# Projecting the third quarter of the keys inside the loop at step 6 instead of among the first tiles

## What was changed

The third quarter leaves the list of first tiles, where its two halves used banks 4 and 5 (`S0`), and joins the table of later projections: its two halves run back to back at the end of step 6, in a pair of banks that they take in turn with the maximum tiles. ScalarE's two evictions move with them. The test `odd_early` and the values' last part stand one tile earlier. The signal `k2_half` is gone, and the first scores wait on other events for banks 4 and 5.

```diff
--- before.py
+++ after.py
@@ -100,7 +100,7 @@
 OUT_AT = {KB * (st + 1) + (2 if st == STAGES - 2 else 1): st for st in range(STAGES - 1)}
 
 
-LATER = {9: ("k", 3), 16: ("v", 0), 23: ("v", 1)}
+LATER = {6: ("k", 2), 9: ("k", 3), 16: ("v", 0), 23: ("v", 1)}
 
 
 
@@ -218,7 +218,7 @@
 
     def key_banks(self, n):
 
-        return S0 if n in (1, 2) and not self.loop else self.pair("k", n)
+        return S0 if n == 1 and not self.loop else self.pair("k", n)
 
     def score_bank(self, u, jj):
         return (QB if u >= LAST_STEPS and u % 2 == 0 and not self.loop else S0) + jj
@@ -371,7 +371,7 @@
 
         names = """rows_of_one rows_begun rows_copied x_loaded x_second index_loaded wk_loaded wq_loaded wv_loaded w_loaded wo_loaded late_loaded const_ready ident_ready ones_ready
             bias_loaded first_masks bias_ready xnT_ready xnT_evac q_ready q0_hi q0_taken q0_mid q0_cut q_taken q_hi q_rested q_mid q_cut dve_pre xn_ready
-            ctx_half k_half k2_half edge_ready edge_cleared edges_again first_row uneven early_summed odd_ready odd_summed odd_counted fast_ready seen_ready seen_summed more_ready pad_ready pad_spread pad_copied
+            ctx_half k_half  edge_ready edge_cleared edges_again first_row uneven early_summed odd_ready odd_summed odd_counted fast_ready seen_ready seen_summed more_ready pad_ready pad_spread pad_copied
             xbo_ready at_ready at_half o_ready x1_taken n2_ready n3_ready turned turn_taken
             proj_ready v_taken tanh_ready rope_read rope_ready gated_ready att_ready att_done ret_ready
             sq_ready y_ready var_ready root_ready side_ready side_taken neg_max exp_ready w_ready pair_ready pair_read
@@ -761,7 +761,7 @@
                     mm.then_inc(c["k_ready"], 1)
 
             def keys(c, n):
-                if c.loop or n in (0, 3):
+                if c.loop or n != 1:
                     take_pair(c, "k", n)
                 for h in range(2):
                     keys_half(c, n, h)
@@ -881,9 +881,9 @@
                 elif c.loop:
                     pe.wait_ge(*c.at("v_evac", NVP))
                 elif jj == 0:
-                    pe.wait_ge(s["k2_half"], 1)
+                    pe.wait_ge(s["xnT_evac"], NB)
                 else:
-                    pe.wait_ge(*c.key("k_taken", 2))
+                    pe.wait_ge(s["q_taken"], 3)
                 out = bank[:, c.score_bank(u, jj), :]
                 for hh in range(2):
                     h = G * g + 2 * jj + hh
@@ -1243,15 +1243,12 @@
 
             odd_late()
             max_tile(only, 4)
-            keys_half(only, 2, 0)
+            odd_early()
             max_tile(only, 5)
-            odd_early()
+            values(only, 3)
             max_tile(only, 6)
-            values(only, 3)
             max_tile(only, 7)
             odd_sums()
-            pe.wait_ge(s["q_taken"], 3)
-            keys_half(only, 2, 1)
             max_tile(only, 8)
             first_rows()
             max_tile(only, 9)
@@ -1349,8 +1346,6 @@
                 ins = act.activation(k_full[:, n % 2, h * HC:(h + 1) * HC], bank[:, c.key_banks(n) + h, 0:HC], ACT.Identity, bias=bk[:, f:f + 1])
                 if h:
                     ins.then_inc(c["k_taken"], 1)
-                elif n == 2 and not c.loop:
-                    ins.then_inc(s["k2_half"], 1)
 
             def keys_out(c, n):
                 for h in range(2):
@@ -1540,13 +1535,11 @@
                 act.activation(unread[:, t * EARLY:t * EARLY + n], mask_all[:, t, 0:n], ACT.Copy, accum_out=early_sums[:, t:t + 1]).then_inc(s["early_summed"], 1)
             queries_out(2)
             queries_out(3)
-            keys_half_out(only, 2, 0)
             values_out(only, 3)
             act.wait_ge(s["odd_summed"], 1)
             act.activation(odd_row[:, 0:ODD_SUMS], bank[0:1, OB, 0:ODD_SUMS], ACT.Copy, accum_out=any_odd[:, :]).then_inc(s["odd_counted"], 1)
             act.wait_ge(s["odd_counted"], 1)
             act.activation(all_fast[:, :], any_odd[:, :], ACT.Relu, scale=-1.0, bias=limit[:, :]).then_inc(s["fast_ready"], 1)
-            keys_half_out(only, 2, 1)
             act.wait_ge(s["rows_begun"], 1)
             act.copy(qstack[MROW:KROWS, 0:2, 0, :], bank[MROW:KROWS, XB, :].rearrange("p (h q) -> p h q", h=2)).then_inc(only["mrows_ready"], 1)
             act.wait_ge(*only.at("rows_turned", 1))
@@ -1659,7 +1652,6 @@
 
             def start_again():
 
-                dve.wait_ge(*only.key("k_taken", 2))
                 dve.wait_ge(*only.key("k_cut", 1))
                 dve.wait_ge(s["q_cut"], 3)
                 dve.wait_ge(*only.at("v_evac", NVP))
```

## The computation

```python
def _L0_xattn_ref(query, key, value, mask, w_q, b_q, w_k, b_k, w_v, b_v, w_o, b_o):
    q = _split_heads(query @ w_q.T + b_q)
    k = _split_heads(key @ w_k.T + b_k)
    v = _split_heads(value @ w_v.T + b_v)
    scale = 1.0 / jnp.sqrt(jnp.asarray(D_K, q.dtype))
    scores = jnp.einsum('bhqd,bhkd->bhqk', q, k) * scale
    scores = jnp.where(mask, jnp.asarray(-jnp.inf, scores.dtype), scores)
    weights = jax.nn.softmax(scores, axis=-1)
    attn = jnp.einsum('bhqk,bhkd->bhqd', weights, v)
    ...
x = x + _L0_xattn_ref(_layernorm(x, axis=-1), ctx_1024, ctx_1024, mask_1x1xSxS2_bk1, ...)
x = x + _L0_attn_ref(_layernorm(x, axis=-1), ...)
x = x + _L0_ffn_ref(_layernorm(x, axis=-1), ...)
```

## Baseline

| quantity | value |
|---|---|
| measured time, median of 3 | 222.93 us (221.44 to 223.75) |
| profiled execution, its own time | 221.62 us |
| its span in the trace | 219.7 us |
| TensorE matmuls (PE) busy | 207.4 us, 94% |
| VectorE (DVE) busy | 142.1 us, 65% |
| ScalarE (ACT) busy | 108.4 us, 49% |
| GpSimd (POOL) busy | 45.0 us, 20% |
| granted TensorE clock | full in every slice |
| one tile's maximum on VectorE (L1724), mean of 64 | 1088 ns |
| chain that ended last: PE / DVE / DMA / SP queue / ACT / issue | 74 / 10 / 5 / 3 / 3 / 3% |

### Its profile

The page is one execution under the profiler, slowest core; times in us unless marked ns, Lnnn a source line. Parts: engine busy times, 40 slices in busy tenths (PEclk is TensorE's granted clock), DMA queues, the critical chain, the costliest instruction groups (busy, mean ns, idle before and its releaser), DMA issues.

```text
span 219.7 us, 5772 instructions
## 1 busy us (share of the span) xinstructions
PE 207.4 (94%) x2386; PEld 125.7 (57%) x2386; DVE 142.1 (65%) x283; ACT 108.4 (49%) x231; POOL 45.0 (20%) x56
## 2 busy tenths in 40 slices
PE   8899998889979999999999999999999998999992
PEld 8466654445447666666666553645758854645341
DVE  3483579997495584989896261774653626594783
ACT  2134767577665685979789770334143241101000
POOL 8307786920540220000000010000030103010000
PEclk9999999999999999999999999999999999999999
DMA  5869864379639800280000000000000000000100
GB/s 172 276 193 279 268 184 117 89 198 224 251 94 214 195 4 3 88 297 10 4 4 3 0 3 0 0 4 0 0 0 3 0 1 0 0 24 0 31 27 28
DMA packets 15792, 18.06 MB, mean 82 GB/s; under 512 B 2640, under 2 KB 14864, under 8 KB 15760
## 3 DMA queue, kind: packets, MB, share of 16 engines
q1 hardware_dynamic: 14464, 17.28, 28.0%
q10 hardware_dynamic: 1296, 0.34, 0.8%
HBM read 9.79 MB, written 0.52 MB: 47 GB/s over the span
## 4 chain that ended last, share of the span: by engine, by line
PE 74%; DVE 10%; DMA 5%; SPq 3%; ACT 3%; issue 3%; POOL 1%; DVEq 0%
PE bank L815 10%; PE bank L1126 10%; PE bank L910 10%; PE bank L892 10%; PE bank L998 8%; DVE cneg L1724 4%; PE bank L772 4%; PE bank L758 4%; PE bank L1106 3%; PE bank L960 3%; DMA ctxT<-in_ctxT 3%; PE bank L1067 2%; PE bank L980 2%; DMA qstack<-xbo 2%; ACT prob L1410 1%
## 5 line engine op out<-in xcount | busy, mean ns | idle before, releaser
L1724 DVE TENSOR_REDUCE cneg<-bank 128x1 f32<-128x896 f32 x64 | 67.5, 1088 | 22.3 <-PE bank L815 22.3
L1410 ACT ACTIVATE prob<-bank 128x512 f32<-128x512 f32 x112 | 64.4, 600 | 13.8 <-PE bank L892 12.3
L892 PE MATMUL bank<-qstack,kstack 100*32 100x256 bf16 x896 | 43.3, 273 | 0.5 <-ACT qstack L1551 0.2
L815 PE MATMUL bank<-kstack,qstack 97*32 97x448 bf16 x512 | 36.4, 354 | 2.3 <-DVE cneg L1724 1.5
L910 PE MATMUL bank<-prob,vals 128*32 128x256 f32 x448 | 34.5, 381 | 0.0
L892 PEld LDWEIGHTS bank<-qstack,kstack 100*32 100x32 bf16 x896 | 23.7, 96 | 18.5 <-ACT prob L1410 2.5
L573 POOL TENSOR_TENSOR nw<-nw,halves 128x2 f32<-128x2 f32 (+1 forms) x10 | 8.2, 823 | 118.0 <-DVE nw L1607 91.6
L998 PE MATMUL bank<-w_late,xnT 128*128 128x512 f32 x48 | 23.5, 605 | 0.1
L815 PEld LDWEIGHTS bank<-kstack,qstack 97*32 97x32 bf16 x512 | 12.1, 95 | 9.9 <-DVE cneg L1724 5.6
L1948 DVE SCALAR_TENSOR_TENSOR x_in<-bank,nwts,x_in 128x256 f32<-128x256 f32 x32 | 15.5, 484 | 2.0 <-PE bank L1126 0.7
L1126 PE MATMUL bank<-ctxT,xnT 128*128 128x512 f32 x30 | 16.0, 614 | 0.0
(11 more groups left out here) (158 smaller groups left out, 254.7 us busy)
## 6 DMA issues: line engine op xcount, KB each, us to landing
kstack<-kpart SPq DMA_DIRECT2D x21, 224.0 KB
w_late<-in_w_ret SPq DMA_DIRECT2D x1, 1536.0 KB
mask_all<-in_mask SPq DMA_DIRECT2D x2, 512.0 KB, 4.9
ctxT<-in_w_exp SPq DMA_DIRECT2D x1, 1024.0 KB
kpart<-in_w_exp SPq DMA_DIRECT2D x1, 1024.0 KB
ctxT<-in_ctxT SPq DMA_DIRECT2D x2, 448.0 KB, 6.1
ctxT<-in_ctxT SPq DMA_DIRECT2D x1, 896.0 KB, 8.2
qstack<-acc SPq DMA_DIRECT2D x12, 64.0 KB, 3.6
```

Of the source, the lines that this page charges most:

```text
L815: mm = pe.matmul(out[j4:j4 + COLS, :], qstack[0:MROW + 1, h, b, qt * P + j4:qt * P + j4 + COLS], kstack[0:MROW + 1, b, h, half_ * HC:(half ...
L892: mm = pe.matmul(out[j4:j4 + COLS, hh * NQ:(hh + 1) * NQ], kstack[0:KROWS, b, h, kt * P + j4:kt * P + j4 + COLS], qstack[0:KROWS, h, b, :] ...
L1410: act.activation(prob[:, n % PROBS, :], bank[:, c.score_bank(u, jj), :], ACT.Exp).then_inc(c["prob_ready"], 1)
L1724: dve.tensor_reduce(cneg[:, st % 2, i:i + 1], bank[:, pair:pair + 2, 0:HC], AXXY, ALU.max, negate=True).then_inc(c["max_read"], 1)
```

## Forecast, written ahead of the run

TensorE was taken to bound both places, with VectorE taking over ahead of the loop. 222.9 us less 2.5 gained there, plus 3.3 in the loop and 0.8 for the SyncE queue, gave 224.5 us, range 221.9 to 226.9.

## On the chip

Slower: a run takes 4.0% more time than it did.

The changed kernel takes 231.55 us (median of 10 runs, 230.35 to 234.84) against 222.53 us before (221.44 to 223.75): ratio 1.0405, 95% interval 1.036 to 1.0449. It is 4% slower, and outside the range that was given. The profiled execution took 233.64 us, 2 us above the median; its span is 231.7 us. A ratio here is that of the fast runs alone (a run more than 1.5% above its kernel's fastest isn't one), so it can differ a little from the quotient of two medians.

What follows compares the result with a forecast made beforehand.

Steps and rivals of the forecast that it cites:

- as the mean of nothing and 2: SyncE queue: stage 2's rows, needed about 65.5 us, queue behind the late weights; 0.8 us added.
- When the weights pass: SyncE queue: third quarter's last part cut about 56 us, weights issued near 58 to 60, flowing until about 66 or 67.
- The price in the loop: Step 6: the third quarter costs 3.20 us on the chain like the fourth, plus some 0.1 us for delayed scores; 3.3 us.
- The gain ahead of the loop: Before the loop: arriving at step 4 about 2.5 us earlier, from emptied TensorE places and a cast no longer stalled.
- the emptied places: First tiles: of 3.5 us taken from TensorE, 1.9 us gained, as VectorE starts tile 8 at 32.7 instead of 34.63 us.
- a cast no longer stalled by GpSimd: Cast of maxima before the loop: 1.46 us beside GpSimd's third-quarter cut against 0.17; stall goes, say 0.6 us usable.
- The sum without the queue: Ahead of and in the loop together: 3.3 us paid less 2.5 us gained, 0.8 us lost, net.

## Afterwards

### Why the prediction was wrong

**The outcome and its cause.** The change made the kernel 9.0 us slower, 222.53 to 231.55 us (ratio 1.0405, 1.036 to 1.0449). The main cause lies in no engine's work but in the order of the transfers: SyncE issues transfers in the order of its program, 2 MB of weights for later blocks stand there behind the third quarter's copies, and these wait for the projection. With the projection at step 6 the weights were issued at 60.35 us instead of 49.17 us, the last of them 3.0 us instead of 10.9 us ahead of the 8 KB of rows that stage 2's first scores need. Those rows took 9.18 us from issue to use; TensorE's matmuls stood still for 6.5 us, and its clock was at half until 78.6 us. When the weights alone were issued ahead of the third quarter's copies, and nothing else was changed, the kernel took 225.08 us against 223.1 us before it on the same chip (ratio 1.0075, 1.0034 to 1.0116): some 3.3 of the 4.05% came back. The same early place in the kernel before won only 0.3% (ratio 0.9966, 0.994 to 0.9992). When the weights alone were held back in the kernel before, to 60.03 us, it took 227.92 us against 221.97 us without any change in the projection; part of these 6 us goes with a half-clock stretch that began before the rows were waited for.

**The step that failed.** The prediction saw that the weights would be issued later in this queue and that stage 2's rows would stand behind them, and sized this term "as the mean of nothing and 2", 0.8 us (that mean would be 1.0). Taking the weights out of the rows' way gave back 3.3%, some 7.3 us; less the 0.3% that the early place wins without the change, it is 3.0%, some 6.6 us. Three readings were short:

- When the weights pass. The forecast had the third quarter cut about 56 us, the weights issued near 58 to 60 us and gone at 66 or 67 us. GpSimd ended the cut at 58.95 us, the weights were issued by 62.5 us, and the rows behind them were there only at 74.7 us. The rate that the forecast used, 2 MB in some 7 us, was that of a stretch in which the weights were nearly alone (412 GB/s from 54 to 56 us before). After the change the packets of their larger part, 1.5 MB, started from 61.42 to 70.46 us, 9.0 us, and from 67.81 us on the fourth quarter's copies moved beside them; with the weights held back in the kernel before it was 4.5 us, from 61.07 to 65.53 us. The rows' own 16 packets of 512 bytes started between 71.09 and 73.12 us, 5.6 to 7.6 us after their issue; before it was 1.3 to 1.5 us. The DMA engines were busy all this time, at 189 to 238 GB/s from 69 to 75 us.
- What comes after. Issuing stage 2's rows ahead of the weights didn't help: 231.53 us. The weights went later still, to 65.07 us, and the rows of stage 3 stood behind what they had pushed back, a table of 768 KB last, and took 5.13 us. A batch moved to a busier time can delay every small transfer behind it; the forecast looked at one.
- What a stop costs beyond its length. The forecast priced none of this. TensorE's last matmul ahead of the stop ended at 68.29 us; the granted clock was 1.00 until 71.75 us and 0.50 from there to 78.58 us, and the eight matmuls of one half of a step's scores took 0.43 us in place of 0.22 us. The two levels are 2.4 and 1.2 GHz. The Trainium skill, "TensorE: Matmul & The Clock Gate", Part 1, has a clock gate that follows TensorE's recent activity with just these two states; this trace agrees in that it has no third level.

The Trainium skill, "DMA: Bandwidth & Descriptors", section "Queues, rings and completion order", says that each DMA engine takes the descriptors of one ring in order, and that one copy may run on fewer than the 16 engines. By that rule the 8 KB wait for all that stands ahead on their own few engines. The trace agrees in that 8 KB took 9.18 us, while no wait for rows was over 0.5 us where the weights had passed; and in that packets of the fourth quarter, issued 0.7 us behind the rows, started at 67.81 us, ahead of the rows' first at 71.09 us. On which engines they ran isn't shown.

**The price in the loop: right.** The third quarter was to cost what the fourth does, 3.20 us, and 0.1 us for the scores that it delays. It took 3.20 us on the chain at step 6, and the weighted values behind it took 0.57 us against 0.44 us.

**The gain ahead of the loop: right in kind, too large.** The forecast was 2.5 us: 1.9 us from the emptied places and 0.6 us from a cast no longer stalled by GpSimd. VectorE did start tile 8 at 32.73 us instead of 34.63 us. Then TensorE, busy for only 1.93 of 4 us from 30 to 34 us, fell to 0.57 of its clock from 34 to 42 us, and its tiles came too late to keep VectorE full; the rows of stage 1 were turned at 45.92 us, no earlier than before (45.71 us). With the weights issued early in both, the kernel with and the kernel without unread matmuls in the emptied places took 226.51 and 225.08 us: the places are worth about 1.4 us, and 1.2 us between single runs at nearly full clock. That the clock's fall takes the rest is argued from the traces, not shown by a run that held the clock up without adding work. The cast fell from 1.50 us to 0.16 us: it no longer overlaps a GpSimd operation that reads and writes the same memory. Even with the unread matmuls in place, the rows of stage 1 were turned at 44.76 us against 45.69 us in the kernel before, both with early weights, 0.9 us earlier. Read from these two traces, that is the cast's part, where 0.6 us was forecast. The Trainium skill, "SBUF — State Buffer", Terms, has a port pair that VectorE and GpSimd lock for a whole instruction; the trace of the kernel before agrees, since the cast that began at 43.65 us ended at 45.18 us, and GpSimd's subtraction, from 43.24 us for 1.90 us, at 45.14 us.

**The sum without the queue.** The forecast without its 0.8 us for the queue was a loss of 0.8 us, 3.3 us paid in the loop less 2.5 us won ahead of it. With the weights early in both kernels the ratios are 1.0075 and 0.9966, a loss of 1.1%, some 2.4 us; two runs of the changed one at a mean clock of 0.998 took 223.0 us, 0.7 us over the median of the other, 222.31 us. Most of what the forecast missed here goes with TensorE's clock; that the clock is its cause isn't shown.

### What to carry to other kernels

A queue that issues in program order ties every transfer to the slowest producer ahead of it: before a producer is moved later, list what stands behind its copies, large transfers first, and move those that wait for nothing ahead of it. When a fix moves a stop to the next consumer without changing the time, ask when the whole batch passes, and whether the fix has moved it later still. Work taken out of a nearly full TensorE stretch can be worth less than its length: 3.5 us were taken out here and some 1.4 us won, where VectorE set the pace next and TensorE's clock fell in some of the runs.

### What was not expected of the hardware

- A transfer of 8 KB took 9.18 us behind 2 MB issued 3.0 us ahead of it, and 6.72 us behind the same weights in the kernel before with them held back.
- Emptying TensorE to 1.93 of 4 us was followed by a mean of 0.57 of its clock over the next 8 us. A half-empty stretch isn't always followed by a fall: in the kernel before TensorE was busy for 2.12 of 4 us from 60 to 64 us, and its clock stayed full. And two kernels with 4.64 and 4.63 of 6 us busy from 58 to 64 us ran at 0.64 and at 1.00 over the next 4 us.
- With the weights early, the same changed kernel took from 222.97 us (mean clock 0.998) to 226.2 us (0.98): the spread of one kernel's runs goes with its clock, if loosely (another run at 0.98 took 224.53 us). The kernel before, with TensorE fuller there, ran at 0.987 to 1.000.
- The change leaves VectorE's casts beside the fourth quarter's cut as they were: 1.46 us at 62.10 us, against 1.47 us at 58.71 us before. A cast of 128x8 costs 0.16 us or nine times that, by what GpSimd does at that moment.
